# Two attention blocks over eight images: plain fp32 u and scores for a third batch, four normalisations on GpSimd, columns and the last half of y on ScalarE's DMA queue, new orders

**Trace summary.** One profiled execution on the slowest core, in us unless ns is written; L12 is line 12 of the kernel. 1 busy time (PEld: TensorE's weight loads), 2 busy tenths in 40 slices (PEclk: granted clock), 3 DMA queues, 4 the chain that ended last, 5 costly groups with the idle time before them and its releaser, 6 DMA issues.

```text
span 59.3 us, 1415 instructions
## 1 busy us (share of the span) xinstructions
PE 54.4 (92%) x435; PEld 52.8 (89%) x435; DVE 47.6 (80%) x167; ACT 43.3 (73%) x128; POOL 35.6 (60%) x66
## 2 busy tenths in 40 slices
PE   1999999998999999999999999999999999998620
PEld 1999999995999999989999999999999999997500
DVE  1015579799899999999989979999999998998520
ACT  0185083998974989999989798978999789873200
POOL 4881036696699986960596660997266973467000
PEclk9999999999999999999999999999999999999995
DMA  0766677230000000000000001100200002022222
GB/s 0 183 199 158 199 223 215 31 32 0 0 11 0 0 6 6 0 0 0 11 0 6 0 0 40 48 0 0 88 11 0 0 0 83 6 88 88 94 88 88
DMA packets 4567, 2.97 MB, mean 50 GB/s; under 512 B 1232, under 2 KB 4560, under 8 KB 4560
## 3 DMA queue, kind: packets, MB, share of 16 engines
q1 hardware_dynamic: 3984, 2.63, 15.4%
q10 hardware_dynamic: 576, 0.26, 1.6%
HBM read 1.84 MB, written 1.05 MB: 49 GB/s over the span
## 4 chain that ended last, share of the span: by engine, by line
PE 79%; DVE 8%; POOL 5%; issue 2%; ACT 1%; DVEq 0%; POOLq 0%
PE bank L1020 12%; PE bank L969 7%; PE bank L971 7%; PE bank L970 7%; PE bank L908 7%; PE bank L1011 6%; PE bank L1075 5%; PE bank L1060 5%; PE bank L990 5%; PE bank L915 4%; PE bank L1027 3%; PE bank L1053 2%; PE bank L1065 2%; PE bank L1069 2%; DVE hT L689 2%
## 5 line engine op out<-in xcount | busy, mean ns | idle before, releaser
L1020 PE MATMUL bank<-vals,probsT 128*128 128x129 f32 x64 | 8.6, 276 | 0.0
L343 POOL TENSOR_TENSOR q<-q,q_max 128x256 f32<-128x256 f32 x8 | 5.0, 623 | 5.9 <-DVE q_max L734 5.9
L348 POOL TENSOR_TENSOR q<-q,q_inv 128x256 f32<-128x256 f32 x8 | 5.0, 623 | 5.3 <-DVE q_inv L742 5.3
L1020 PEld LDWEIGHTS bank<-vals,probsT 128*128 128x128 f32 x64 | 7.8, 191 | 0.0
L635 DVE BATCH_NORM_STATS2 stats<-bank 128x6 f32<-128x256 f32 x8 | 3.4, 428 | 4.3 <-PE bank L915 4.3
L472 ACT ACTIVATE probs<-bank,neg_smax 128x256 f32<-128x256 f32 x16 | 6.7, 477 | 0.2 <-DVE neg_smax L701 0.2
L354 POOL TENSOR_TENSOR y_all<-x,y_bias 128x256 f32<-128x256 f32 x8 | 5.9, 751 | 0.6 <-DVE y_bias L682 0.6
L285 POOL TENSOR_TENSOR rstd<-var_g,neg_half 128x1 f32<-128x1 f32 (+2 forms) x4 | 3.3, 820 | 4.7 <-DVE var_g L657 4.6
L908 PE MATMUL bank<-rest 128*128 128x256 f32 x16 | 4.8, 438 | 1.3 <-DVE rest L759 1.3
L338 POOL TENSOR_TENSOR x_all<-x_all,val_bias 128x256 f32<-128x256 f32 x8 | 5.9, 734 | 0.0
L1075 PE MATMUL bank<-m_s,qT 128*128 128x128 f32 x32 | 5.1, 283 | 0.8 <-ACT m_s L517 0.5
(11 more groups left out here) (127 smaller groups left out, 188.8 us busy)
## 6 DMA issues: line engine op xcount, KB each, us to landing
out_y<-y_all SPq DMA_DIRECT2D x8, 128.0 KB, 1.7
x_all<-in_x SPq DMA_DIRECT2D x3, 256.0 KB, 4.1
x_all<-in_x SPq DMA_DIRECT2D x2, 128.0 KB, 2.5
w<-in_L_conv_w_qkv SPq DMA_DIRECT2D x1, 192.0 KB, 4.3
wq_s<-in_L_conv_wq ACTq DMA_DIRECT2D x1, 64.0 KB, 2.7
wk_s<-in_L_conv_wk ACTq DMA_DIRECT2D x1, 64.0 KB, 2.7
wv_s<-in_L_conv_wv ACTq DMA_DIRECT2D x1, 64.0 KB, 3.7
wo_s<-in_L_conv_wo ACTq DMA_DIRECT2D x1, 64.0 KB, 3.8
```

The costliest lines, as they stand in the source:

```text
L343: pool.tensor_tensor(grouped(q[:, b, :]), grouped(q[:, b, :]), over_heads(q_max[:, b, :]), ALU.subtract).then_inc(qsh_ready, 1)
L1020: m = pe.matmul(att_ps[:, j, :], probsT[:, b % RING, k, j * P:(j + 1) * P], vals[:, b, k, :], start=(k == 0), stop=(k == J - 1))
```

**Starting point.**

| | us |
|---|---|
| median of 2 runs | 60.8 (60.7 to 60.91) |
| the profiled execution | 61.02, its span 59.3 |
| TensorE (PE) busy | 54.4 (92% of the span), 435 matmuls |
| VectorE (DVE) busy | 47.6 (80%) |
| ScalarE (ACT) busy | 43.3 (73%) |
| GpSimd (POOL) busy | 35.6 (60%) |
| share of PE in the chain that ended last | 79% |

**Computes.**

```python
def _L0_conv_ref(x, gn_scale, gn_bias, wq, bq, wk, bk, wv, bv, wo, bo):   # x: (8, 16, 16, 128) fp32
    h = group_norm(x, gn_scale, gn_bias)                # 32 groups of 4 channels
    q = conv1x1(h, wq, bq); k = conv1x1(h, wk, bk); v = conv1x1(h, wv, bv)   # each (8, 256, 128)
    scores = jnp.einsum('bqc,bkc->bqk', q, k) * c ** (-0.5)
    attn = jax.nn.softmax(scores, axis=-1)
    out = jnp.einsum('bqk,bkc->bqc', attn, v).reshape(b, hh, ww, c)
    return conv1x1(out, wo, bo) + x

def _L1_conv_ref(x, w_qkv, b_qkv, w_out, b_out, gamma, beta):
    qkv = jnp.einsum('nhwc,cd->nhwd', x, w_qkv) + b_qkv       # 8 heads of 16 channels
    q = softmax(q, axis=-1)      # over the 16 channels of a head
    k = softmax(k, axis=-2)      # over the 256 pixels
    context = jnp.einsum('nelk,neld->nekd', k, v)
    out = jnp.einsum('nekd,nelk->neld', context, q)
    out = jnp.einsum('nhwc,cd->nhwd', out, w_out) + b_out
    return x + out * jax.nn.sigmoid(gamma) + beta
```

**Change tried.**

- Batch 2's u and scores are plain fp32, as those of batches 0 and 1 were; its high and low parts are no longer made.
- h of batches 4 to 7 is computed on GpSimd instead of VectorE.
- Of the four 128-element columns, gn_scale alone stays on SyncE's queue; the other three are loaded from ScalarE's queue, ahead of its table load.
- The last batch's y is computed, added and stored in two halves with a PSUM bank each; the second half's store is issued by ScalarE.
- The PSUM banks are dealt out anew: four for xT instead of three; among others qT has no bank in common with u any more.
- The orders of all four engines and the places of the zero matmuls are new (16 before, 16 after).

Cut to its core:

```diff
     SCALE = float(C) ** -0.5
     X_LOADS = [(0, 1), (1, 2), (2, 4), (4, 6), (6, 8)]
     STAT_SETS = [(0, 1), (1, 2), (2, 4), (4, 8)]
-    PLAIN_U = (0, 1)
+    PLAIN_U = (0, 1, 2)
     PLAIN_K = ()
-    POOL_H = ()
+    POOL_H = (4, 5, 6, 7)
     RING = 4
+    XT_BANKS, S_BANKS = (0, 7, 6, 1), (0, 1, 4)
+    BANK = {
+        "wT": 5, "fold": 5, "a_bias": 1, "a": 3, "wvT": 2, "wvo": 3, "stats": 4, "y_bias": 0,
+        "val_bias": 7, "u": 2, "val": 3, "att": 5, "x1T": 6, "kT": 7, "qT": 1, "k": 4,
+        "x1k": 0, "ctx": 5, "m": 3, "y": 2, "last_y0": 6, "last_y1": 4,
+    }
     assert C == P and J == 2 and B == 8
 
...
         def xT_ps(b):
-            return banks[(1, 5, 2)[b % 3]][:, 0:L]
+            return banks[XT_BANKS[b % len(XT_BANKS)]][:, 0:L]
 
         def s_ps(b):
-            return banks[b % 3][:, :].rearrange("p (j l) -> p j l", j=J)
-
-        wT_ps = banks[0][:, 0:2 * C]
...
+        y_ps = banks[BANK["y"]][:, 0:J * C]
+        last_y_ps = [banks[BANK[n]][:, 0:C] for n in ("last_y0", "last_y1")]
...
             load_x(2)
-            for n, v in ((GNS, gn_scale), (GNB, gn_bias), (BQ, bq), (BV, bv)):
-                sp.dma_start(vec[:, n:n + 1], column(v)).then_inc(columns_in, 16)
+            sp.dma_start(vec[:, GNS:GNS + 1], column(gn_scale)).then_inc(scale_in, 16)
             load_x(3)
             load_x(4)
...
-            for b in range(B):
+            for b in range(B - 1):
                 after(sp, y_ready, b)
                 sp.dma_start(y_d[b], y_all[:, b, :]).then_inc(stored, 16)
-            sp.wait_ge(stored, 16 * B)
+            sp.wait_ge(half_y_ready[0], 1)
+            sp.dma_start(last_half(y_d[B - 1], 0), last_half(y_all[:, B - 1, :], 0)).then_inc(stored, 16)
+            sp.wait_ge(stored, 16 * (B + 1))
 
...
             constants()
             set_rstd(0)
+            v_bias_rows()
             set_rstd(1)
-            v_bias_rows()
             set_rstd(2)
-            w1_low()
             sigmoid_plus()
             a_low()
-            h_low(2)
+            x_plus_bias(0)
+            x_plus_bias(1)
+            set_rstd(3)
...
+            h_norm_pool(4)
+            h_norm_pool(5)
+            h_norm_pool(6)
...
+            x1_plus_bias(5)
+            x1_plus_bias(6)
             q_normal(6)
+            q_normal(7)
             x1_plus_bias(7)
-            q_normal(7)
...
                 act.dma_start(wo_s[:, :], wo).then_inc(wo_in, 16)
+                for n, v in ((GNB, gn_bias), (BQ, bq), (BV, bv)):
+                    act.dma_start(vec[:, n:n + 1], column(v)).then_inc(columns_in, 16)
                 act.wait_ge(ident_ready, 1)
...
             weight_loads()
+            qk_copy()
             xT_copy(0)
-            qk_copy()
+            xT_copy(1)
+            xT_copy(2)
...
+            q_exp(7)
             m_copy(5)
-            q_exp(7)
             x1k_copy(7)
             m_copy(6)
             m_copy(7)
+            act.wait_ge(half_y_ready[1], 1)
+            act.dma_start(last_half(y_d[B - 1], 1), last_half(y_all[:, B - 1, :], 1)).then_inc(stored, 16)
...
-                    dve.wait_ge(columns_in, 16 * 4)
+                    dve.wait_ge(scale_in, 16)
...
+            def y_half_rows(j):
+                after(dve, x1b_ready, B - 1)
+                dve.wait_ge(half_y_done[j], 1)
+                half = last_half(y_all[:, B - 1, :], j)
+                dve.tensor_tensor(half, last_y_ps[j], half, ALU.add).then_inc(half_y_ready[j], 1)
+
...
-            set_variances_own(1)
             set_scales(0)
             fold_copy()
-            set_means(2)
+            h_norm(0)
...
+            s_max(0)
             set_scales(2)
+            set_variances_own(3)
             h_norm(2)
-            s_max(0)
-            channel_stats(7)
-            set_means(3)
-            h_norm(3)
-            val_bias_rows()
-            set_variances_own(3)
             set_neg_means(3)
             s_max(1)
-            u_low(2)
+            val_bias_rows()
+            h_norm(3)
+            sigmoid()
             set_variances(3)
-            sigmoid()
...
-            h_norm(4)
-            h_norm(5)
...
             y_rows(4)
             ctx_mask(6)
             q_sums(7)
+            q_recip(7)
+            k_recip(6)
             q_turn_back(6)
-            q_recip(7)
+            ctx_mask(7)
             y_rows(5)
-            ctx_mask(7)
+            k_recip(7)
             q_turn_back(7)
-            k_recip(7)
             y_rows(6)
-            y_rows(7)
+            y_half_rows(0)
+            y_half_rows(1)
...
         def _(pe):
-            def turn_over(n):
+            def turn_over(n, bank):
 
                 for _ in range(n):
-                    pe.matmul(rest_ps, rest[:, 0:P], rest[:, :], start=True, stop=True)
+                    pe.matmul(banks[bank][:, 0:L], rest[:, 0:P], rest[:, :], start=True, stop=True)
...
+            def y_half(j):
+                after(pe, m_ready, B - 1)
+                after(pe, qT_ready, B - 1)
+                pe.matmul(last_y_ps[j], qT[:, B - 1, j * P:(j + 1) * P], m_s[:, B - 1, :], start=True,
+                          stop=True).then_inc(half_y_done[j], 1)
+
             pe.wait_ge(rest_set, 1)
-            turn_over(10)
+            turn_over(10, 0)
             pe.wait_ge(ident_ready, 1)
             x_transposes(0)
-            turn_over(2)
+            x_transposes(1)
             qk_transposes()
-            x_transposes(1)
+            turn_over(1, 4)
             means(0)
-            turn_over(2)
+            turn_over(4, 6)
             x_transposes(2)
-            pe.wait_ge(xT_copied, 1)
             x_transposes(3)
             variances(0)
             a_product()
             wv_transpose()
-            turn_over(1)
             pe.wait_ge(var_ready, 1)
+            turn_over(1, 4)
             means(1)
             bias_products()
+            pe.wait_ge(xT_copied, 1)
+            x_transposes(4)
+            pe.wait_ge(xT_copied, 2)
+            x_transposes(5)
+            variances(1)
+            pe.wait_ge(a_full_ready, 1)
             wvo_product()
-            variances(1)
-            turn_over(1)
+            pe.wait_ge(xT_copied, 4)
             a_bias_product()
-            pe.wait_ge(xT_copied, 2)
-            x_transposes(4)
+            x_transposes(6)
             pe.wait_ge(var_ready, 2)
             means(2)
-            pe.wait_ge(xT_copied, 3)
-            x_transposes(5)
             u_plain(0)
-            pe.wait_ge(xT_copied, 4)
-            x_transposes(6)
+            val_product(0)
+            pe.wait_ge(a_bias_ready, 1)
+            x_transposes(7)
             variances(2)
-            val_product(0)
             s_plain(0)
             u_plain(1)
-            pe.wait_ge(xT_copied, 5)
-            x_transposes(7)
+            pe.wait_ge(xT_copied, 6)
+            val_bias_product()
+            means(3)
             pe.wait_ge(val_ready, 1)
             val_product(1)
-            val_bias_product()
             s_plain(1)
-            means(3)
             p_transposes(0)
-            u_product(2)
+            u_plain(2)
             pe.wait_ge(val_ready, 2)
             val_product(2)
             variances(3)
             att_product(0)
-            pe.wait_ge(u_lo_ready, 1)
-            u_product(3)
             p_transposes(1)
-            pe.wait_ge(val_ready, 3)
-            val_product(3)
-            s_product(2)
+            pe.wait_ge(var_ready, 4)
...
             y_product(5)
             m_product(6)
             ctx_product(7)
+            pe.wait_ge(m_ready, 7)
+            m_product(7)
             pe.wait_ge(y_ready, 6)
             y_product(6)
-            m_product(7)
-            pe.wait_ge(y_ready, 7)
-            y_product(7)
+            y_half(0)
+            y_half(1)
```

More of the change, by code:

```diff
@@ L151, in build @@
-        m_ps = banks[1][:, 0:C]
-        y_ps = banks[5][:, 0:J * C]
+            return banks[S_BANKS[b % len(S_BANKS)]][:, :].rearrange("p (j l) -> p j l", j=J)
+        wT_ps = banks[BANK["wT"]][:, 0:2 * C]
+        fold_ps = banks[BANK["fold"]][:, 0:2]
+        a_bias_ps = banks[BANK["a_bias"]][:, 0:1]
+        a_ps = banks[BANK["a"]][:, 0:C]
+        wvT_ps, wvo_ps = banks[BANK["wvT"]][:, 0:C], banks[BANK["wvo"]][:, 0:C]
+        dev_ps, var_ps = (banks[BANK["stats"]][:, n * B:(n + 1) * B] for n in range(2))
@@ new lines, in build @@
+        y_bias_ps = banks[BANK["y_bias"]][:, 0:C]
+        val_bias_ps = banks[BANK["val_bias"]][:, 0:C]
+        u_ps = banks[BANK["u"]][:, 0:L]
+        val_ps = banks[BANK["val"]][:, 0:J * C].rearrange("p (j c) -> p j c", j=J)
+        att_ps = banks[BANK["att"]][:, 0:J * (C + 1)].rearrange("p (j c) -> p j c", j=J)
+        x1T_ps = banks[BANK["x1T"]][:, 0:L]
+        kT_ps = banks[BANK["kT"]][:, 0:L]
+        qT_ps = banks[BANK["qT"]][:, 0:L]
+        k_ps = banks[BANK["k"]][:, 0:L]
+        x1k_ps = banks[BANK["x1k"]][:, 0:C]
@@ L155, in build @@
+        ctx_ps = banks[BANK["ctx"]][:, 0:C]
```

(433 more changed lines are left out.)

**Predicted.** TensorE was taken as the wall from about 14 to 50 us, with gains only at the two ends. 60.8 + 0.24 - 0.5 - 0.8 - 0.1 = 59.6 us; likeliest 59.7, range 58.9 to 60.6.

**Outcome.** Change in run time: +7.2%.

The kernel takes 67.06 us (median of 11 executions, 65.02 to 68.77), against 60.91 us before (median of 10): slower, ratio 1.072 [1.065, 1.079]. The ratio is taken from the fast executions alone, which of the kernel after are only the two at 65.02 and 65.53 us, so it is smaller than the quotient of the two medians, 1.10. The profiled execution took 67.42 us, its span is 65.6 us, 6.3 more than the span before.

A forecast was written before the change was run, and what follows sets the result against it.

The forecast's parts named there:

- its way to the other side: Columns behind ScalarE's queue start ScalarE and bias products late, GpSimd holds up scores: 61.3 us; no chance of its own.
- The other half of the rival: In the middle, GpSimd with four steps more holds up scores; no size or chance of its own, within the 61.3 us.
- The start: PE's idle time for the last four batches' statistics is filled by earlier transposes of x: about - 0.5 us.
- the plain products: TensorE's work on batch 2: plain u 0.44 us against 0.36 split, plain scores 0.88 against 0.72; together + 0.24 us.
- the tail: Last batch: mask and product m come first, last y needs no bank of the y before: - 0.8 us.
- The end at 56.4 us: Last half additions, about 0.21 us each, should end near 56.4 us, where the last addition ended at 57.17.
- The halved store: At the end, two smaller last stores in place of one save perhaps 0.1 us.

**Why the prediction was wrong.**

- **The main cause of the slower time** is the late landing of three 0.5 KB columns. Issued by ScalarE, the last of them (bv) landed 8.15 us after its issue at 3.69 us; on SyncE's queue before the change it had taken 3.7 us. TensorE stood 4.0 us in front of the bias products, and all other engines with it. It stood there for bv because one semaphore counts the three columns together: the bias products read gn_bias alone, which had landed at about 7.1 us. No run gave that column a semaphore of its own. With the columns on time the work between the bias products and the first product that needs bq takes 1.42 us (7.74 to 9.16 us), so by estimate about that much of the wait could have been filled, not all of it. With only these loads put back on SyncE's queue the changed kernel took 60.04 us instead of 67.06; with only these loads moved, the kernel before went from 61.11 to 66.06 us.
- **The loss has two parts.** The bias products start 4.14 us later than with the columns on time (11.88 against 7.74 us). From there to the first transposes of probabilities the kernel needs 9.53 us instead of 6.41, 3.12 us more, because the granted clock is 0.50 from about 12 to 18 us. That this is the clock's doing is shown by filling the wait with 32 zero matmuls: the clock stayed at 1.00 and the same stretch took 6.28 us, although it began at 11.64 us. Together 7.26 us, the difference of the two profiled executions (67.42 and 60.11 us, 7.31). The Trainium skill ("TensorE: Matmul & The Clock Gate", the section "Part 1: The HAM clock gate") says that the gate knows the levels 1.2 and 2.4 GHz and falls to the lower when the array is idle; this trace agrees, with a granted clock of 1.00, a wait of 4.0 us, and then 0.50.
- **Why the columns were late**: beside them ran the loads of SyncE's queue (x's last two, bo, w_qkv and those behind them), which also started earlier once the columns no longer stood before them. With SyncE's loads held until the columns had landed, bv took 3.0 us, on the same queue behind the same weights. The Trainium skill ("DMA: Bandwidth & Descriptors", the section "Issuing engines are not separate DMA queues") says that transfers of all issuing engines run on the same 16 DMA engines and interleave; these runs agree, with 3.0 us while SyncE's loads were held back and 8.2 us beside them. How much is owed to the shared engines and how much to the 1.4 us by which the bulk loads now start earlier (x's last two at 2.69 instead of 4.12 us) was not separated.
- **The step that failed** is the sum's silence on the columns: it had no term for their landing. The prediction named their move only as its way to the other side, as a late start of ScalarE and of the bias products worth 61.3 us in all. It read the move as one of issue time; what counted was when the last column lands, and nothing in it held the price of a standing TensorE, the clock. The direction of that rival was right, its size off by about 6 us. The other half of the rival, GpSimd holding up the scores, did not happen: outside the start TensorE waits only 0.5 us, in the tail, and from the first transposes of probabilities to the last addition the changed kernel took 42.0 us with the columns late or on time, 0.5 less than the kernel before.
- **The rest of the forecast came out in its sum, in part by luck.** Without the moved columns the change is worth 1.07 us (61.11 to 60.04, ratio 0.983 [0.976, 0.991]); the forecast sum was 1.2.
  - The start: 0.5 us forecast, and the first transposes of probabilities come at 14.15 instead of 14.68 us, 0.53 earlier, with the same batches' work done. But the 0.5 us had been read from a row of the weight load (idle 0.57); the matmul in the same place waited 0.17 us. That wait is gone, and so is a zero matmul of 0.23 us that stood between the bias products and these transposes and now stands ahead of both; the rest is not accounted for.
  - Behind them: 42.00 us instead of 42.49, a gain of 0.49, where + 0.24 for the plain products and - 0.8 for the tail had been put together to - 0.56. Here two misses nearly cancel. Up to the mask of the last batch's context it takes 39.53 us instead of 39.63, so 0.10 less and not 0.24 more; why, no run separates. From that mask to the end of the last addition it takes 2.47 us instead of 2.86, so 0.39 less and not 0.8. The end at 56.4 us, forecast for the tail's gain alone, came at 56.15 (before 57.17) because the other parts moved it too.
  - The halved store brought nothing: 2.12 us from the last addition to the end, 2.13 before, where 0.1 had been forecast.

The rows of the kernel before: the zero matmul, the wait of the matmul, and the first transposes of probabilities. Its last batch's mask starts at 54.31 us and its last addition at 56.75, 0.42 long.

```profile
8.67 0.23 PE bank L908
...
14.29 0.39 PE L960 MATMUL bank<-mv,own_less_group 128*128 128x4 f32 x2 [0.17 <-DVE mv L641]
...
14.68 0.49 PE bank L1011 x4
```

The mask and the last addition with the columns back on SyncE's queue:

```profile
53.68 0.29 DVE L769 TENSOR_TENSOR ctxT<-bank,head_mask 128x128 f32<-128x128 f32 x1
...
55.63 0.52 DVE L780 TENSOR_TENSOR y_all<-bank,y_all 128x128 f32<-128x128 f32 x2
```

**What to carry to other kernels.**

A tiny load that a whole chain waits for is priced by when it lands, not by who issues it: keep it in the queue ahead of the bulk loads, since on another engine's queue it runs beside them and may land up to 5 us later, by an amount that differed from run to run here (5.5, 5.7 and 8.2 us to landing). Give a load that is needed early a semaphore of its own, so that no product waits for columns that it does not read; this was not tried here. A wait that stops TensorE for some microseconds is paid again behind it as slow matmuls, here 3.1 us for 4.1 us of wait; look at the granted clock of the stretch after each large idle gap. When a change bundles loads and new orders, test the loads by themselves first: here two kernels with one edit each split it into a loss of about 5 to 7 us and a gain of 1.1.

**What the runs showed of the hardware.**

- Three loads of 128 elements of 4 bytes, issued by ScalarE at 2.7 to 3.7 us, landed after 4.4, 5.3 and 8.2 us beside bulk loads and after 3.4, 3.2 and 3.0 us without them; in three profiled executions, each of another kernel, with the columns on that queue beside bulk loads, bv took 5.5, 5.7 and 8.2 us.
- Shorter waits of TensorE than 4.0 us were followed by the half clock too: after a wait of 2.0 us, in the kernel before with the columns moved, the granted clock was 0.50 from 12 to 14 us; after one of 1.1 us, with SyncE's loads held back, it was 0.50 from 11 to 13 us.
- From 8 to 12 us of the kernel after the DMA engines were busy for a share of 0.43 only, at 105 GB/s, while a column and bulk loads were still under way; the w_qkv load took 8.1 us there and 4.3 before. What they waited for no view shows; it stays open.
- Early in every profiled execution the matmuls are slow although the granted clock reads 1.00. The first ten zero matmuls took 2.50 us in each. With the columns back on SyncE's queue, four of them took 0.86 us at 5.6 us:

```profile
5.57 0.86 PE bank L927 x4
```

  0.21 us each, against 3.94 / 32 = 0.12 us each at 7.7 us when the wait was filled with them. The clock row can't be trusted for the first microseconds.
- One execution of the kernel after, at 66.97 us, had a mean granted clock of 1.00, although it was as slow as the others (67.06 us in the middle, most at 0.95). Either the half clock does not follow in every execution or the record missed it there; no trace of it was kept, so this stays open.
